# A gated cross-attention and FFN block: quantised row tiles of the first block transposed by DMA, merged exponentials, and halved tiles at the stage ends

## The chip, the cores and the metric

The kernel runs on one core of one Trainium2 chip. The metric is the device time of one execution in microseconds (us), the median of several runs. A profile is the trace of one execution; its span is the time from the first to the last instruction on the core.

## The reference, cut to what matters

There are two residual steps on x (2 x 2048 rows of 512). The first is additive cross-attention to 77 text rows per batch: for every row and every text position a tanh over 512 features, and a weighted sum of them. The second is an FFN whose activations and weights are rounded to 8-bit integers; the two activation scales are the maximum over a whole tensor, so everything before them must be finished before the first value can be scaled.

```python
x = x + tanh(g_xattn) * xattn(layernorm(x), ctx)
x = x + tanh(g_ffn) * ffn(layernorm(x))

# xattn
h   = tanh(txt_proj[:, None, :, :] + feat_proj[:, :, None, :] + b)   # rows x 77 x 512
rho = einsum('bftd,d->bft', h, w) + (1 - q_mask) * NEG
att = softmax(rho)
txt_h = einsum('bft,btd->bfd', att, ctx)
out = tanh(txt_h . Wcw + bcw) * features + tanh(txt_h . Wcb + bcb)

# ffn; quant(v) = clip(round(v / scale), -128, 127) * scale, scale from max|v| of the whole tensor
xq   = quant(x)
h    = quant(silu(xq @ Wg.T) * (xq @ Wu.T))
out  = h @ Wd.T
```

## The kernel before, in words

The engines run programs written out by hand, and semaphores tie them together; nothing is scheduled by a tool. An engine works off its instructions in order, so an instruction that waits holds up all that stand behind it on that engine. SyncE (SP) issues nearly all DMAs, from one queue.

**The tanh stage.** The work of the attention is cut into pieces: one text position and one block of 128 features, for many rows at once. VectorE (DVE) adds the text's column to the features (`add_text`, L743), ScalarE (ACT) takes the tanh over several pieces at once (a unit, L537), TensorE (PE) reduces them with the weight vector to scores (`score`, L1118 and L1123). The sums lie in a ring of three units, so DVE can be at most three units ahead of PE. There are three parts of 308 pieces: the first batch with 2048 columns a piece (3 pieces a unit), the second batch but for its last 512 rows (1536 columns, 4 pieces a unit), and these last 512 rows (512 columns, 12 pieces a unit and two units of 4 at the end). What is to be done at which piece stands in tables such as `SHIFT_AT` and `SUMS_AT`: the scores of the batch that is finished are worked off between the pieces of the next part. For a batch `bt` and each of four column blocks `c`: PE transposes the scores, DVE subtracts the maximum (`soft_shift`), ACT takes the exponential (`exp_scores`, L530; `EXP_AFTER` says after which unit), and DVE sums the exponentials and their products (`soft_sums`, L779 to L790). The second batch's four exponentials are thus taken, and its sums made, inside the third part. DVE waits for an exponential at the head of `soft_sums`:

```python
def soft_sums(bt, c):
    n, nq = Q4 * bt + c, ROWQ[bt]
    dve.wait_ge(exp_done, n + 1)
```

In the text below the units of the third part are numbered from 0: before, units 0 to 24 have 12 pieces, and units 25 and 26 have 4.

**Between the stages.** After the last unit come the last softmax, the two gates (tanh, L544), a chain of small DVE steps to the first quantisation scale, and a maximum over the partitions by a PE transpose (L1209). PE is given dummy matmuls (`keep_warm`, L1069) in such gaps.

**The FFN's first half.** Rows are taken in 8 blocks of 512 (4 tiles of 128). ACT scales a tile to integers (`scale_x`, L557), DVE clips it (`quantise_x`, L980) into one of two buffers `xq`, and it is transposed into `xqT`. The first block's four tiles are transposed on PE (`transpose_xq`, L1220) and copied by ACT (`copy_xqT`, L563), and as each arrives PE computes the first three steps for its 128 columns (`first_rows`, L1234). All other tiles are transposed by DMA (`transpose_in`, L389), which SP issues between the loads of x (L394). Then follow the steps m = 0 to 87: gate and up product (L1257), Silu (L582), product (L1000), maximum (L1003). The maxima give the second scale.

**The FFN's second half.** ACT scales a tile of h to integers (`scale_h`, L593), DVE clips it (`clip_h`, L1016), PE multiplies (11 matmuls a tile, 32 tiles, L1274), DVE scales and adds the residual (L1030, L1033), SP stores.

Of the kernel before, what the change touches and what calls it, by code (L numbers as in the profile page):

```python
# [5 lines left out]
def flamingo_gated_block(nc, x, ctx_in, q_mask, g_xattn, g_ffn, Ws, W, w, b, Wcw, bcw, Wcb, bcb,  # L6
# [26 lines left out]
    XSLOT = 7  # L33

# [26 lines left out]
    with stack:  # L61
# [94 lines left out]
        hm = sb("hm", [P, RB * IC])  # L156
# [59 lines left out]
        xq_transposed = sem("xq_transposed")  # L216
        up_done = sem("up_done")
        xqT_ready = sem("xqT_ready")
        xqT_in = sem("xqT_in")
# [102 lines left out]
        EXP_AFTER = {UNIT_OF[at] + 1: f for at, f in SHIFT_AT.items()}  # L322
        SUMS_AT = {PER_B + at: (0, c) for c, at in enumerate((66, 76, 86, 96))}
# [11 lines left out]
        def _(sp):  # L335
# [46 lines left out]
            def transpose_in(n):  # L382
                rb, j = n // 4, n % 4
                sp.wait_ge(xq_ready, n + 1)
                if n > 4:
                    sp.wait_ge(xqT_in, 16 * (n - 4))
                if rb >= 2 and j == 0:
                    sp.wait_ge(up_done, IC * (rb - 1))
                sp.dma_start_transpose(xqT[:, rb % 2, :, j * P:(j + 1) * P], xq[:, n % 2, :]).then_inc(xqT_in, 16)  # L389

            for n in range(TILES):
# [3 lines left out]
                if n - 3 >= 4:  # L395
# [11 lines left out]
            def residual_in(n):  # L407
# [3 lines left out]
                elif n < XSLOT:  # L411
                    sp.wait_ge(up_done, IC * (RB - 1 if n < 5 else RB))
# [8 lines left out]
            for n in range(TILES):  # L421
# [7 lines left out]
                if q >= 1 and k < SPILLED and j % 2 == 0:  # L429
# [3 lines left out]
                    sp.wait_ge(hq_ready, 4 * (k + 1))  # L433
                    cut = slice(*cuts[c])
                    sp.dma_start(h_slots[:, slot2[k], cut, :], h_spill[k][:, cut, :]).then_inc(h_loaded[k], 16)
            for n in range(TILES - 2, TILES):
                store_out(sp, n)
            for s in range(3):
                sp.wait_ge(out_stored[s], 16 * len(range(s, TILES, 3)))
# [28 lines left out]
        def _(act):  # L468
# [58 lines left out]
            def exp_scores(bt, c):  # L527
                act.wait_ge(shifted, Q4 * bt + c + 1)
                es = e_sb[:, c, 0:ROWQ[bt] * KG * 32]
                nc.scalar.activation(es, es, ACT.Exp).then_inc(exp_done, 1)  # L530

            for u in range(UNIT_OF[EARLY], len(UNITS)):
# [5 lines left out]
                if u in EXP_AFTER:  # L538
                    exp_scores(*EXP_AFTER[u])
# [20 lines left out]
            def copy_xqT(n):  # L560
                rb, j = n // 4, n % 4
                act.wait_ge(xq_transposed, n + 1)
                nc.scalar.activation(xqT[:, rb % 2, :, j * P:(j + 1) * P],  # L563
                                     bankb(6 + n % 2)[:, 0:D].rearrange("p (k c) -> p k c", k=EC),
                                     ACT.Identity).then_inc(xqT_ready, 1)

            scale_x(0)
            for n in range(4):
                if n + 1 < 4:
                    scale_x(n + 1)  # L570
                copy_xqT(n)
            for rb in range(RB):
                for i in range(IC):
# [6 lines left out]
                    if m >= 2:  # L580
                        act.wait_ge(h_ready, m - 1)
                    nc.scalar.activation(sg[:, m % 2, :], bank(m % 3), ACT.Silu, scale=sgux[:, i, 0:1])\  # L582
# [21 lines left out]
            for j in range(4):  # L604
                scale_h(0, j)
# [8 lines left out]
        def _(dve):  # L614
# [175 lines left out]
            def soft_last():  # L790
# [10 lines left out]
                dve.wait_ge(exp_done, n + 1)  # L801
# [185 lines left out]
            link(v.tensor_tensor(tb[:, :], ta[:, :], mean[:, :], ALU.mult))  # L987
            link(v.scalar_tensor_tensor(resB[:, :], gate_ws[:, 1, :], tg[:, 0:1], tb[:, :], ALU.mult, ALU.subtract))
            for rb in range(RB):
                for i in range(IC):  # L990
# [7 lines left out]
                    if rb >= SLOTS and i == 0:  # L998
                        dve.wait_ge(h_stored[rb - SLOTS], 16 * NC)
# [305 lines left out]
```

## Time and profile before

| what | before |
|---|---|
| median of 3 runs | 1363.75 us (1363.37 to 1365.46) |
| the profiled execution's own time | 1363.46 us |
| its span | 1361.7 us |
| mean granted TensorE clock | 0.965 |
| busy: ACT / DVE / PE | 1243.7 us (91%) / 1171.2 us (86%) / 1120.5 us (82%) |

The busy shares are means over stages with different limits: the tanh stage runs to about 1107 us, the first half of the FFN from about 1121 to 1277 us, the second half from there to the end. A stage is read by which wait ends last in it.

### The profile page before, as it was taken

How to read it: one execution, taken by the hardware profiler on the slowest of the kernel's cores; microseconds unless marked ns; L12 is line 12 of the kernel's file. 1: busy time of each engine (PE TensorE's matmuls, PEld its weight loads, DVE VectorE, ACT ScalarE, POOL GpSimd, SP SyncE). 2: the span in 40 equal slices, each digit the busy share in tenths (PEclk: the TensorE clock that was granted, in tenths of full speed). 3: DMA queues.
4: the chain of work that ended last, by engine and by line, in shares of the span. 5: the costliest groups of instructions: out<-in, count | busy, mean ns of one | idle time of the engine just before them, and what ended most of it. 6: DMA issues, size and time to landing. Idle time of an engine off the chain costs nothing.

```text
span 1361.7 us, 17105 instructions
## 1 busy us (share of the span) xinstructions
PE 1120.5 (82%) x7029; PEld 358.1 (26%) x7051; DVE 1171.2 (86%) x1684; ACT 1243.7 (91%) x452; POOL 13.7 (1%) x32
## 2 busy tenths in 40 slices
PE   7897678788777887689798798797667689999998
PEld 5321112111122221122122122121111145444443
DVE  7988899988999998788989888777899958888776
ACT  5999999999999999999999999999999966555695
POOL 4000000000000000000000000000000000000000
PEclk9999899999888999899999999999998899999999
DMA  6000011100111001000000100000000004723195
GB/s 226 1 16 10 22 54 55 54 9 8 39 39 39 17 16 37 1 0 1 1 22 22 45 1 1 0 0 0 1 1 0 1 7 142 223 77 93 55 374 199
DMA packets 45106, 65.13 MB, mean 48 GB/s; under 512 B 19003, under 2 KB 21067, under 8 KB 45029
## 3 DMA queue, kind: packets, MB, share of 16 engines
q1 hardware_dynamic: 44128, 63.72, 14.4%
q8 instruction: 55, 0.90, 0.3%
q10 hardware_dynamic: 197, 0.32, 0.1%
q14 instruction: 22, 0.18, 0.0%
q0 software_dynamic: 704, 0.01, 0.0%
HBM read 46.20 MB, written 14.16 MB: 44 GB/s over the span
## 4 chain that ended last, share of the span: by engine, by line
ACT 78%; PE 19%; DVE 2%; issue 1%; DMA 0%; SPq 0%; DVEq 0%
ACT big L537 77%; PE ps L1257 10%; PE ps L1274 6%; PE ps L1056 1%; PE ps L1123 1%; PE ps L1234 0%; PE ps L1069 0%; ACT big L478 0%; PE ps L1045 0%; DMA wgu<-in_x_dram 0%; DVE big L1000 0%; ACT big L492 0%; ACT big L530 0%; ACT big L521 0%; DVE big L708 0%
## 5 line engine op out<-in xcount | busy, mean ns | idle before, releaser
L537 ACT ACTIVATE big<-big 128x6144 f32<-128x6144 f32 x204 | 1056.8, 5308 | 0.0
L743 DVE TENSOR_SCALAR big<-big,atxt 128x1536 f32<-128x1536 f32 (+2 forms) x915 | 795.1, 922 | 121.1 <-PE ps L1118 116.0
L1118 PE MATMUL ps<-big,wslide 128*32 128x512 f32 x4312 | 608.1, 621 | 184.3 <-ACT big L537 181.8
L1118 PEld LDWEIGHTS ps<-big,wslide 128*32 128x32 f32 x4312 | 131.9, 112 | 602.1 <-ACT big L537 308.8
L1257 PE MATMUL ps<-aux,wgu 128*128 128x512 bf16 x666 | 146.0, 379 | 0.7
L1056 PE MATMUL ps<-big,aux 128*128 128x512 f32 x256 | 141.6, 643 | 1.5 <-ACT big L478 1.2
L1123 PE MATMUL ps<-big,wslide 128*32 128x512 f32 x616 | 91.5, 713 | 38.6 <-ACT big L537 38.6
L582 ACT ACTIVATE aux<-ps,sgux 128x512 f32<-128x512 f32 x88 | 60.4, 688 | 68.8 <-PE ps L1257 65.0
L1257 PEld LDWEIGHTS ps<-aux,wgu 128*128 128x128 bf16 x680 | 66.5, 98 | 80.0
L1000 DVE SCALAR_TENSOR_TENSOR big<-ps,sgux,aux 128x512 f32<-128x512 f32 x88 | 66.0, 750 | 17.6 <-PE ps L1257 13.2
L1274 PE MATMUL ps<-wd,wgu 128*128 128x512 bf16 x344 | 75.6, 379 | 0.4
L1056 PEld LDWEIGHTS ps<-big,aux 128*128 128x128 f32 x256 | 39.3, 189 | 100.7 <-issue 98.9
L1003 DVE TENSOR_REDUCE hm<-big 128x1 f32<-128x512 f32 x88 | 60.4, 686 | 3.0
L593 ACT ACTIVATE big<-big,gmax 128x1408 int16<-128x1408 f32 x32 | 46.1, 1454 | 3.5 <-DVE gmax L963 3.5
L1123 PEld LDWEIGHTS ps<-big,wslide 128*32 128x32 f32 x616 | 21.2, 125 | 105.2 <-ACT big L537 58.8
L1274 PEld LDWEIGHTS ps<-wd,wgu 128*128 128x128 bf16 x352 | 34.4, 98 | 41.3
L1030 DVE TENSOR_TENSOR aux<-ps,aux 128x512 f32<-128x512 f32 x32 | 21.9, 684 | 14.1 <-DMA out_dram<-aux 7.9
L601 ACT ACTIVATE aux<-aux,resB,resA 128x512 f32<-128x512 f32 x32 | 25.6, 801 | 4.8 <-DVE aux L1033 4.7
L557 ACT ACTIVATE aux<-aux,ab 128x512 int16<-128x512 f32 x32 | 25.6, 803 | 3.7 <-DVE ab L970 3.7
L1069 PE MATMUL ps<-identb 128*128 128x128 bf16 x372 | 24.6, 230 | 0.3 <-DVE cols L679 0.3
L1069 PEld LDWEIGHTS ps<-identb 128*128 128x128 bf16 x372 | 23.8, 105 | 2.7 <-issue 2.1
L1033 DVE TENSOR_TENSOR aux<-aux 128x512 f32<-128x512 f32 x32 | 22.1, 692 | 1.1
(165 smaller groups left out, 404.2 us busy)
## 6 DMA issues: line engine op xcount, KB each, us to landing
aux<-in_x_dram SPq DMA_DIRECT2D x96, 256.0 KB, 2.8
out_dram<-aux SPq DMA_DIRECT2D x32, 256.0 KB, 3.3
hidden_spill<-big SPq DMA_DIRECT2D x6, 768.0 KB, 4.3
big<-hidden_spill SPq DMA_DIRECT2D x6, 768.0 KB, 6.1
wgu<-in_x_dram SPq DMA_DIRECT2D x11, 256.0 KB, 7.3
aux<-in_L_ffn_w_gate_dram SPq DMA_DIRECT2D x11, 256.0 KB, 2.6
aux<-in_L_ffn_w_up_dram SPq DMA_DIRECT2D x11, 256.0 KB, 3.0
aux<-in_L_ffn_w_down_dram SPq DMA_DIRECT2D x4, 704.0 KB, 4.0
```

Source lines behind the costliest of these rows:

```text
L537: nc.scalar.activation(unit, unit, ACT.Tanh).then_inc(tanh_done, 1)
L582: nc.scalar.activation(sg[:, m % 2, :], bank(m % 3), ACT.Silu, scale=sgux[:, i, 0:1])\
L593: nc.scalar.activation(h_int[:, slot2[q], :, j, 0:P], part, ACT.Copy, scale=gmax[:, 3:4]).then_inc(hu_ready, 1)
L743: v.tensor_scalar(ring[:, place(p)], src, atxt[:, e, bt * T + t:bt * T + t + 1], None, ALU.add).then_inc(sums_ready, 1)
L1000: v.scalar_tensor_tensor(h_slots[:, rb % SLOTS, i, :], bank(3 + m % 3), sgux[:, i, 1:2], sg[:, m % 2, :], ALU.mult, ALU.mult).then_inc(h_r ...
L1003: v.tensor_reduce(hm[:, m:m + 1], h_slots[:, rb % SLOTS, i, :], AX, ALU.max, apply_absolute_value=True).then_inc(dve_step, 1)
L1056: last = mm(bank(FB[n % 2]), w_sb[:, k, e * P:(e + 1) * P], xnT[:, k, part * 512:(part + 1) * 512], start=(k == 0), stop=(k == EC - 1), sk ...
L1069: mm(bank(to)[:, 0:P], identb[:, :], identb[:, :], start=True, stop=True)
L1118: last = mm(bank(k)[32 * part:32 * part + 32, :], wslide[:, e, 31 - g:63 - g], unit[:, part * 512:(part + 1) * 512], start=(e == 0 and g = ...
L1123: last = mm(bank(LB)[32 * j:32 * j + 32, :], wslide[:, e, 31 - g:63 - g], unit, start=(e == 0 and g == 0), stop=True, skip_group_check=True)
L1257: last = mm(bank(3 * g + m % 3), wgu8[:, 2 * k + g, i * P:(i + 1) * P], xqT[:, rb % 2, k, :], start=(k == 0), stop=(k == EC - 1))
L1274: last = mm(bank(n % 6), hq[:, q % 2, i, j * P:(j + 1) * P], wd[:, i, :], start=(i == 0), stop=(i == IC - 1))
```

## The change

Seven edits. (1) The first block's tiles are transposed by DMA as well; the PE transposes and the ACT copies go, and each of the four tiles of a block has a semaphore of its own, so that SP no longer waits for a transpose before it issues the next. (2) Each batch's four exponentials become one, after the unit that held the last of the four; the first batch's sums move from pieces 66, 76, 86, 96 to 80, 88, 96, 104 of the second part, and the second batch's sums stay. (3) The third part ends with units of 8, 8 and 4 pieces instead of 12, 4 and 4, and 16 dummy matmuls stand before each of the three units 22, 23 and 24 instead of 30 before one. (4) The first gate has its own signal. (5) The last step of the FFN's first half, m = 87, is computed in two halves of 256 columns. (6) The first tile of the second half is scaled and clipped in two parts of 5 and 6 blocks, and 42 dummy matmuls stand ahead of it instead of 60. (7) The last tile is computed, added and stored in two halves of 256 columns.

```diff
+    HALVES = (slice(0, 256), slice(256, 512))
+    FEW = 5
-    for stage, sizes in enumerate(([3] * (STAGE // 3) + [STAGE % 3], [4] * (STAGE // 4), [12] * (STAGE // 12) + [4] * 2)):
+    for stage, sizes in enumerate(([3] * (STAGE // 3) + [STAGE % 3], [4] * (STAGE // 4), [12] * (STAGE // 12 - 1) + [8, 8, 4])):
...
-        EXP_AFTER = {UNIT_OF[at] + 1: f for at, f in SHIFT_AT.items()}
-        SUMS_AT = {PER_B + at: (0, c) for c, at in enumerate((66, 76, 86, 96))}
+        EXP_AFTER = {UNIT_OF[at] + 1: bt for at, (bt, c) in SHIFT_AT.items() if c == Q4 - 1}
+        SUMS_AT = {PER_B + at: (0, c) for c, at in enumerate((80, 88, 96, 104))}
         SUMS_AT.update({LAST + at: (1, c) for c, at in enumerate((180, 204, 228, 252))})
...
                 sp.wait_ge(xq_ready, n + 1)
-                if n > 4:
-                    sp.wait_ge(xqT_in, 16 * (n - 4))
                 if rb >= 2 and j == 0:
                     sp.wait_ge(up_done, IC * (rb - 1))
-                sp.dma_start_transpose(xqT[:, rb % 2, :, j * P:(j + 1) * P], xq[:, n % 2, :]).then_inc(xqT_in, 16)
+                sp.dma_start_transpose(xqT[:, rb % 2, :, j * P:(j + 1) * P], xq[:, n % 2, :]).then_inc(xqT_in[j], 16)
...
-                if n - 3 >= 4:
+                if n >= 3:
                     transpose_in(n - 3)
...
-            def exp_scores(bt, c):
-                act.wait_ge(shifted, Q4 * bt + c + 1)
-                es = e_sb[:, c, 0:ROWQ[bt] * KG * 32]
+            def exp_scores(bt):
+                act.wait_ge(shifted, Q4 * (bt + 1))
+                es = e_sb[:, :, 0:ROWQ[bt] * KG * 32]
                 nc.scalar.activation(es, es, ACT.Exp).then_inc(exp_done, 1)
...
             for c in range(2):
-                last = nc.scalar.activation(gate_ws[:, c, :], num[:, c, :], ACT.Tanh, bias=scal[:, 4 + c:5 + c])
-            last.then_inc(ws_ready, 1)
+                nc.scalar.activation(gate_ws[:, c, :], num[:, c, :], ACT.Tanh, bias=scal[:, 4 + c:5 + c])\
+                  .then_inc(ws_ready, 1)
...
-            scale_x(0)
             for n in range(4):
-                if n + 1 < 4:
-                    scale_x(n + 1)
-                copy_xqT(n)
+                scale_x(n)
...
-            for j in range(4):
+            for chunks in (slice(0, FEW), slice(FEW, IC)):
+                nc.scalar.activation(h_int[:, slot2[0], chunks, 0, 0:P], h_slots[:, slot2[0], chunks, 0:P], ACT.Copy,
+                                     scale=gmax[:, 3:4]).then_inc(hu_ready, 1)
+            for j in range(1, 4):
                 scale_h(0, j)
...
             def soft_sums(bt, c):
                 n, nq = Q4 * bt + c, ROWQ[bt]
-                dve.wait_ge(exp_done, n + 1)
+                dve.wait_ge(exp_done, bt + 1)
...
                 dve.wait_ge(xu_ready, n + 1)
-                if 2 <= n < 6:
-                    dve.wait_ge(xq_transposed, n - 1)
-                if n >= 6:
-                    dve.wait_ge(xqT_in, 16 * (n - 5))
+                if n >= 2:
+                    dve.wait_ge(xqT_in[(n - 2) % 4], 16 * ((n - 2) // 4 + 1))
...
+                    if m == RB * IC - 1:
+                        for n, rows in enumerate(HALVES):
+                            dve.wait_ge(silu_done, m + 1 + n)
+                            dve.wait_ge(up_done, m + 1 + n)
+                            v.scalar_tensor_tensor(h_slots[:, rb % SLOTS, i, rows], bank(3 + (m + n) % 3)[:, rows],
+                                                   sgux[:, i, 1:2], sg[:, m % 2, rows], ALU.mult, ALU.mult)\
+                             .then_inc(h_ready, 1)
+                            dve.wait_ge(h_ready, m + 1 + n)
+                            v.tensor_reduce(hm[:, m + n:m + n + 1], h_slots[:, rb % SLOTS, i, rows], AX, ALU.max,
+                                            apply_absolute_value=True).then_inc(dve_step, 1)
...
+                    if n == TILES - 1:
+                        dve.wait_ge(x1_ready, n + 1)
+                        for h, cols in enumerate(HALVES):
+                            dve.wait_ge(down_done, n + 1 + h)
+                            v.tensor_tensor(y[:, n % 3, cols], bank((n + h) % 6)[:, cols], scol[:, cols], ALU.mult)\
+                             .then_inc(y_scaled, 1)
...
-                if p == UNITS[-3][0]:
-                    keep_warm(30, 0)
+                if p in (UNITS[-5][0], UNITS[-4][0], UNITS[-3][0]):
+                    keep_warm(16, 0)
                 score(p)
...
-            keep_warm(34)
+            keep_warm(64)
...
-                pe.wait_ge(xqT_ready, t + 1)
+                pe.wait_ge(xqT_in[t], 16)
...
-            transpose_xq(0)
-            for t in range(1, BTL):
-                transpose_xq(t)
-                first_rows(t - 1)
-            first_rows(BTL - 1)
+            for t in range(BTL):
+                first_rows(t)
...
-            keep_warm(60)
+            keep_warm(42)
```

On ACT, in the third part: L530 (now L532) is the exponential, L537 (now L539) the tanh of a unit. Before:

```order
L537 ACTIVATE big<-big 128x6144 [waits sums_ready] x69
L530 ACTIVATE big<-big 128x288 [waits shifted]
L537 ACTIVATE big<-big 128x6144 [waits sums_ready]
L530 ACTIVATE big<-big 128x288 [waits shifted]
L537 ACTIVATE big<-big 128x6144 [waits sums_ready] x3
L530 ACTIVATE big<-big 128x288 [waits shifted]
L537 ACTIVATE big<-big 128x6144 [waits sums_ready]
L530 ACTIVATE big<-big 128x288 [waits shifted]
L537 ACTIVATE big<-big 128x6144 [waits sums_ready] x11
L537 ACTIVATE big<-big 128x2048 [waits sums_ready] x2
```

And now:

```order
L539 ACTIVATE big<-big 128x6144 [waits sums_ready] x74
L532 ACTIVATE big<-big 128x4x288 [waits shifted]
L539 ACTIVATE big<-big 128x6144 [waits sums_ready] x10
L539 ACTIVATE big<-big 128x4096 [waits sums_ready] x2
L539 ACTIVATE big<-big 128x2048 [waits sums_ready]
```

The first three exponentials have moved behind five more units, to the place that the fourth had with its neighbours; ten units of 12 pieces follow where eleven did.

On SP, from the fourth load of x on: L394 (now L392) is a load, L389 (now L387) a transpose of a quantised tile. Before:

```order
L394 DMA aux<-in_x_dram 128x512 [waits xu_ready] x5
L389 DMA_TRANSPOSE aux<-aux 128x4x128 [waits xq_ready]
L394 DMA aux<-in_x_dram 128x512 [waits xu_ready]
L389 DMA_TRANSPOSE aux<-aux 128x4x128 [waits xqT_in,xq_ready]
L394 DMA aux<-in_x_dram 128x512 [waits xu_ready]
```

And now:

```order
L392 DMA aux<-in_x_dram 128x512 [waits xu_ready]
L387 DMA_TRANSPOSE aux<-aux 128x4x128 [waits xq_ready]
L392 DMA aux<-in_x_dram 128x512 [waits xu_ready]
L387 DMA_TRANSPOSE aux<-aux 128x4x128 [waits xq_ready]
L392 DMA aux<-in_x_dram 128x512 [waits xu_ready]
L387 DMA_TRANSPOSE aux<-aux 128x4x128 [waits xq_ready]
L392 DMA aux<-in_x_dram 128x512 [waits xu_ready]
L387 DMA_TRANSPOSE aux<-aux 128x4x128 [waits xq_ready]
```

Four loads that stood in a row now each have a transpose behind them, and no transpose waits for the one before.

## Rows read from the trace of the kernel before

**Rows 1.** The profile's page, part 4: shares of the chain that ended last, by engine.

```profile
ACT 78%; PE 19%; DVE 2%; issue 1%; DMA 0%; SPq 0%; DVEq 0%
```

**Rows 2.** Groups by line and shape: count, busy us and mean ns, idle before.

```profile
L537 ACT ACTIVATE big<-big 128x6144 f32<-128x6144 f32 x201 | 1049.9, 5349 | 0.0
...
L743 DVE TENSOR_SCALAR big<-big,atxt 128x512 f32<-128x512 f32 x308 | 123.5, 480 | 5.0 <-PE ps L1123 2.8 <-PE ps L1118 2.2
...
L1000 DVE SCALAR_TENSOR_TENSOR big<-ps,sgux,aux 128x512 f32<-128x512 f32 x88 | 66.0, 750 | 17.6 <-PE ps L1257 13.2 <-ACT aux L582 3.1
...
L1003 DVE TENSOR_REDUCE hm<-big 128x1 f32<-128x512 f32 x88 | 60.4, 686 | 3.0
```

**Rows 3.** The chain that ended last, in order: start us, us, what.

```profile
620.92 0.41 ACT big L530
...
1046.10 0.33 ACT big L530
...
1046.43 52.18 ACT big L537 x10
```

**Rows 4.** DVE's timeline in the third part: start us, us, instruction, count.

```profile
1041.82 0.75 DVE L779 TENSOR_TENSOR aux<-big,crow 128x576 f32<-128x576 f32 x1
...
1043.70 9.59 DVE L743 TENSOR_SCALAR big<-big,atxt 128x512 f32<-128x512 f32 x24
...
1077.89 20.66 DVE L743 TENSOR_SCALAR big<-big,atxt 128x512 f32<-128x512 f32 x52
```

**Rows 5.** The timeline of ACT and PE at the tanh stage's end.

```profile
1056.70 50.71 ACT L537 ACTIVATE big<-big 128x6144 f32<-128x6144 f32 x11
...
1098.65 4.48 PE L1123 MATMUL ps<-big,wslide 128*32 128x512 f32 x24 [2.44 <-ACT big L537]
...
1103.06 1.85 PE L1069 MATMUL ps<-identb 128*128 128x128 bf16 x30
...
1104.84 4.50 PE L1123 MATMUL ps<-big,wslide 128*32 128x512 f32 x40
```

**Rows 6.** One stretch of it by engine: busy us, then PEclk, DMA share, GB/s.

```profile
1099.00:1100.00 1.00, 1.00 (x8) 0.22 (x4) 0.00 (x0) 1.00 (x1) 0.00 (x0) 0.50 0.00 0
```

**Rows 7.** The timeline from the gates to the FFN's first steps.

```profile
1115.07 0.53 ACT L544 ACTIVATE gate_ws<-soft,scal 128x32 f32<-128x32 f32 x2 [2.42 <-DVE soft L934]
...
1115.63 0.19 DVE L945 TENSOR_TENSOR ta<-gate_ws,tgr 128x32 f32<-128x32 f32 x1 [0.60 <-ACT gate_ws L544]
...
1119.44 2.06 PE L1069 MATMUL ps<-identb 128*128 128x128 bf16 x34
...
1120.78 1.52 ACT L557 ACTIVATE aux<-aux,ab 128x512 int16<-128x512 f32 x2 [3.67 <-DVE ab L970]
...
1121.63 0.29 DVE L980 TENSOR_SCALAR aux<-aux 128x512 bf16<-128x512 int16 x1 [0.74 <-ACT aux L557]
...
1123.14 1.51 PE L1234 MATMUL ps<-aux,wgu 128*128 128x128 bf16 x24
...
1126.28 2.84 PE L1234 MATMUL ps<-aux,wgu 128*128 128x128 bf16 x48
```

**Rows 8.** SP's timeline in the first block: issue of a load and of a transpose.

```profile
1137.68 0.58 SPq L394 DMA_DIRECT2D aux<-in_x_dram  x1
1139.40 1.20 SPq L389 DMA_TRANSPOSE aux<-aux  x1
...
1143.52 0.33 SPq L394 DMA_DIRECT2D aux<-in_x_dram  x1
```

**Rows 9.** The 28 transposes of L389: from issue to landing.

```profile
DMA to landing us min/median/max: 2.4/2.4/4.3
```

**Rows 10.** The chain between the FFN's halves, and at the end.

```profile
1276.78 0.70 DVE hm L1003
...
1278.39 3.35 PE ps L1069 x60
...
1358.48 0.69 DVE aux L1033
```

More of the change, by code:

```diff
@@ L215, in flamingo_gated_block @@
         xq_ready = sem("xq_ready")
-        xq_transposed = sem("xq_transposed")
         up_done = sem("up_done")
-        xqT_ready = sem("xqT_ready")
-        xqT_in = sem("xqT_in")
+        xqT_in = [sem(f"xqT_in{k}") for k in range(4)]
         gate_done = sem("gate_done")
@@ L999, in _ @@
                         dve.wait_ge(h_stored[rb - SLOTS], 16 * NC)
+                    if m == RB * IC - 1:
+                        for n, rows in enumerate(HALVES):
+                            dve.wait_ge(silu_done, m + 1 + n)
[6 more added lines that the diff above has]
+                                            apply_absolute_value=True).then_inc(dve_step, 1)
+                            steps[0] += 1
+                        break
                     v.scalar_tensor_tensor(h_slots[:, rb % SLOTS, i, :], bank(3 + m % 3), sgux[:, i, 1:2],
@@ L1017, in clip_h @@
                                 ALU.max, ALU.min).then_inc(hq_ready, 1)
-            for j in range(4):
+            for n, chunks in enumerate((slice(0, FEW), slice(FEW, IC))):
+                dve.wait_ge(hu_ready, n + 1)
+                v.tensor_scalar(hq[:, 0, chunks, 0:P], h_int[:, slot2[0], chunks, 0, 0:P], -QMAX - 1.0, QMAX,
+                                ALU.max, ALU.min).then_inc(hq_ready, 1)
+            for j in range(1, 4):
                 clip_h(0, j)
@@ L1256, in _ @@
                         for k in range(EC):
+                            if m == RB * IC - 1:
+                                break
                             last = mm(bank(3 * g + m % 3), wgu8[:, 2 * k + g, i * P:(i + 1) * P],
                                       xqT[:, rb % 2, k, :], start=(k == 0), stop=(k == EC - 1))
-                        last.then_inc(up_done if g else gate_done, 1)
+                        if m < RB * IC - 1:
+                            last.then_inc(up_done if g else gate_done, 1)
+            m = RB * IC - 1
+            for n, rows in enumerate(HALVES):
+                for g in range(2):
+                    pe.wait_ge(silu_done if g == 0 else h_ready, m - 2 + n)
+                    for k in range(EC):
+                        last = mm(bank(3 * g + (m + n) % 3)[:, rows], wgu8[:, 2 * k + g, (IC - 1) * P:IC * P],
+                                  xqT[:, (RB - 1) % 2, k, rows], start=(k == 0), stop=(k == EC - 1))
+                    last.then_inc(up_done if g else gate_done, 1)
             keep_warm(12)
@@ L1276, in _ @@
                     last.then_inc(down_done, 1)
+            for h, cols in enumerate(HALVES):
+                pe.wait_ge(y_scaled, TILES - 6 + h)
+                for i in range(IC):
+                    last = mm(bank((TILES - 1 + h) % 6)[:, cols], hq[:, (RB - 1) % 2, i, 3 * P:4 * P], wd[:, i, cols],
+                              start=(i == 0), stop=(i == IC - 1))
+                last.then_inc(down_done, 1)
 _INS = ['x', 'ctx_1024', 'mask_BxS2_ik0', 'g_xattn', 'g_ffn', 'L0_xattn_Ws', 'L0_xattn_W', 'L0_xattn_w',
```

57 lines of the change are left out of this document (29 added, 28 removed).

## The prediction

> **What bounds the kernel now.** I read the chain that ended last first. ACT holds 78% of it [rows 1]: nearly all of that is the tanh stage, where the 201 units of 6144 columns stand back to back with no idle time ahead of them [rows 2]. Ten units in a row take 52.18 us, so one takes 5.22 us [rows 3]. In this stage a microsecond taken off ACT is a microsecond gained, and whatever leaves ACT without sums is a microsecond lost. Then I read DVE's timeline where the change moves a wait (the third part), the tail of the stage on PE, the handover to the FFN row by row, and the two places where the chain goes through DVE between and after the FFN's halves. Inside the halves PE is the bound and the change does nothing to its work, so a shift at their start goes through to the end.
>
> **Edit 2, the merged exponentials: what ACT saves.** On the chain a 384-column exponential takes 0.41 us and a 288-column one 0.33 us [rows 3]; that is 0.09 us fixed and 0.83 ns a column, the slope of the tanh units too. One of 4 x 384 columns takes 1.37 us in place of 1.64, one of 4 x 288 takes 1.05 us in place of 1.32: together 0.54 us less on ACT.
>
> **What it makes DVE wait for.** The first batch's sums were moved back: their last one starts 24 pieces, six units, after the first, and the first stands after piece 80, four units past the exponential's unit 16. The ring lets DVE reach piece 80 only when PE has used unit 16, later than the exponential that follows tanh 16 at once. I see no wait there. Four sums and one weight job in 24 pieces is dense, but DVE starts with about two units in hand; I put it at 0.
>
> The second batch's sums were not moved. The first, before piece 180 of the third part, used to need only the exponential behind unit 8; now it needs the merged one behind unit 13. In the trace DVE reaches that place at 1041.82 [rows 4]. The last exponential of before starts on the chain at 1046.10, the end of tanh 13 [rows 3]. In the changed kernel tanh 13 ends 0.27 us (first batch) and 3 x 0.33 us (three exponentials gone) earlier, at 1044.84, and the merged exponential at 1045.89. So DVE stands still for some 4 us with the adds of unit 15 behind the wait, and only unit 14 is ready for ACT in that time.
>
> How much of that reaches ACT? From its first sums at 1041.82 DVE is continuously busy to the adds of unit 21, which start at 1077.89 [rows 4]: 36.07 us for four sums (1.88 us each: 1041.82 to 1043.70) and 72 adds (24 in 9.59). The twelfth add of unit 21 is done 11 x 0.397 + 0.48 us later ([rows 2] has the 480 ns), at 1082.74. ACT wants unit 21 at 1046.43 + 7 x 5.218 = 1082.96 [rows 3]. So before DVE had 0.2 us in hand at that place, having lost 1.88 + 24 x 0.4 - 10.44 = about 1 us of its lead with every sum. After the wait the same 40.92 us of DVE work starts at 1045.93, and unit 21 is ready at 1086.85 instead of 1082.74. ACT starts it at 1086.9, 3.93 us later than before, and loses another 0.13 us because a tanh that waited doesn't overlap its predecessor's end (5349 ns for one against 5218 a unit). In pieces: a stop of about 1.8 us before unit 15 and three of about 1 us before units 17, 19 and 21, 4.6 us in all, less the 0.54 saved. From there on DVE needs 4.8 us a unit and ACT 5.22, so nothing more is lost. **Term A: +4.06 us** at ACT's last tanh. It needs only that DVE comes to the wait before 1045.9.
>
> **Edit 3, the tail.** Before, ACT ends at 1056.70 + 50.71 = 1107.41 and PE's scores at 1104.84 + 4.50 = 1109.34 [rows 5]. PE was late for two reasons: unit 23's twelve pieces ran at the half clock (4.48 us; the granted clock was 0.50 there [rows 6]), and 30 dummies took 1.85 us after them. The columns and the number of units of the new tail are the same, so ACT ends at 1111.47. Its 20 last pieces in 4.50 us give 0.225 us a piece. PE does unit 23 from 1102.7 to 1105.5 at the full clock, 16 dummies, unit 24 by 1108.3, unit 25 from 1109.7, and the last 4 pieces from 1111.5 to 1112.4: 3.08 us later than before. **Term B: -0.98 us** (bounds -1.1, if the last unit costs no more than its pieces, and 0 at the half clock for the last unit).
>
> **Edit 4.** The two gate tanhs take 0.53 us together [rows 7]; DVE's chain can start after the first. **Term C: -0.24 us** (0.2 to 0.27).
>
> **Edit 1, the first block.** I count from the start of the first `scale_x`, 1120.78 [rows 7]. Before, a tile is transposed on PE and copied by ACT after its clip, the first PE steps start at +2.36 (1123.14) and the last of the four ends at 1126.28 + 2.84, that is +8.34. Now: the first clip is done at +1.14 (1121.63 + 0.29). SP has by then issued the load that became free at +0.84. A transpose takes 1.20 us to issue and a load 0.33 to 0.58 [rows 8], and they alternate, so the four transposes start every 1.20 + 0.57 + 0.08 = 1.85 us, from +1.2: the last at +6.75. This is slower than PE's 1.42 us for a tile's 24 matmuls (2.84 / 2), so SP sets the pace. A transpose lands 2.4 us after its issue in the median, up to 4.3 [rows 9]. Here each has 256 KB of x just ahead of it on the same queue, so I take 3.0. The two `xq` buffers don't bind: the fourth clip waits for the second transpose, landed at +6.05. The last tile is there at +9.75, its steps end at +11.2. **Term D: +2.9 us.** From below: loads at 0.33 and landing at 2.4 give 1.2 + 3 x 1.61 + 2.4 + 1.47 = +9.9, a loss of 1.6. From above: 4.3 for every landing makes the clips bind, the last transpose goes out at +7.7 and the steps end at +13.5, a loss of 5.1. The further transposes keep their places; the dropped wait on the one before takes nothing off the path, because the next block's tiles were in time already: PE has no idle there.
>
> The Trainium skill (VectorE: DVE Perf Modes, "Rules for kernel authors") says to transpose 128 x 128 on TensorE where a PSUM destination will do, and by DMA otherwise, and its table of the three paths has 390 ns against 1309 ns. By this difference paid once, as an estimate, the first block would lose 0.9 us and the sum would be 2 us lower; the trace agrees in sign, and its 2.4 us to landing is longer than the table's figure.
>
> **Edit 5, the last step in halves.** DVE has the product (750 ns) and the maximum (686 ns) of step 86 to finish [rows 2], 1.47 us that end about 0.2 us ahead of PE's last matmul. A DVE operation takes 0.19 us for 32 columns [rows 7] and 0.69 for 512, 1.04 ns a column; so two products of 256 columns (483 ns) and two maxima (420 ns) are 1.7 to 1.9 us in place of 1.5. What the overlap with PE gains, the fixed costs take: **0** (-0.03 to +0.22).
>
> **Edit 6.** After the PE transpose of the maximum, 60 dummies take 3.35 us on the chain [rows 10]; 18 fewer are 18 x 0.056 = 1.0 us. The first part of the tile (5 of 11 blocks) is clipped some 0.3 us before PE gets there, the second part half a microsecond before PE wants it. **Term E: -1.03 us.**
>
> **Edit 7.** At the end the chain has a scaling and an addition of 0.69 us each, up to 1359.17, and then 2.5 us of storing to the span's end at 1361.7 [rows 10]. By the same slope, halves of 256 columns cost 0.27 us less each, -0.54; the 128 KB store I put at 0.3 us less (0 to 0.6, about the share of the 2.5 us that moves bytes). PE's 22 half-width matmuls cost 0.03 more. **Term F: -0.8 us.**
>
> **The sum.** 4.06 - 0.98 - 0.24 + 2.9 + 0 - 1.03 - 0.8 = +3.9 us. The profiled execution took 1363.46 us, 1.76 us of it around the span, and lies 0.29 us under the median. On its own time the sum gives 1367.4; with half of that offset I say **1367.5 us**.
>
> **Rivals.**
> - *DVE isn't stopped, or ACT doesn't feel it: no change.* The place is the wait before piece 180. If DVE came there after 1045.9, or had 4.6 us of lead over ACT at unit 15 besides, term A would be -0.54 and the sum -0.7: 1362.8. For it: DVE is 86% busy over the kernel, and the ring holds three units. Against it: DVE came at 1041.82, and had 0.2 us left at unit 21. Chance 0.13.
> - *The clock.* The dummies before the first block's steps start at 1119.44 (34 in 2.06 us [rows 7]); 64 end at about +2.5, the first tile lands at +4.2, so PE waits 1.7 us there and then works 1.42 us in every 1.85. After a wait of 2.44 us a burst of scores ran at 1.2 GHz, 0.50 of the full 2.4 [rows 5, 6]. The same in the last two tiles would add 1.4 to 2.8 us, in the last 20 pieces up to 3: 1369 to 1371. Against it: in the gaps of the handover before, the clock stayed at the full level. The Trainium skill (TensorE: Matmul & The Clock Gate, Part 1) calls the slow clock the default state that activity releases; by that, the dummies are what holds it off. Chance 0.14.
> - *The DMA transposes cost little.* Every landing at 2.4 and loads at 0.33, with 0.3 us more won at the store: 1365.4, within 0.2%. Chance 0.10.
> - My own sum, 1366 to 1368.6: 0.63.
>
> **Numbers.** 0.2% of the median, 2.7 us, is about what a measurement of this kernel can tell from no change: slower begins at 1366.5. My own case lies above it but for a tenth; the clock case wholly; the no-stop case and the cheap transposes lie within, with a little of the first below 1361. That makes slower 0.68, the same 0.28, faster 0.04. The range of 8 in 10 runs from 1364.9 to 1369.6: it leaves out most of the no-stop case and the worst of the clock.
>
> **What the profile will show.** Term A right: DVE idle about 4 us before the first 576-column product of the third part, released by ACT's L532, and ACT's tanh with four stops of 1.8, 1, 1 and 1 us released by DVE's add. Wrong: ACT without idle there. Term B: ACT's last tanh to PE's last score 1 us or less, at full clock. Term D: transposes on SP every 1.85 us and PE waiting for DMA before each of the four groups of 24 matmuls; the fourth ends about 11.2 us after the first `scale_x`. Terms E and F: 42 dummies, and about 0.9 us from the last matmul to the end of the last add. Most harmful to the forecast would be a landing far from 3 us, or a DVE that comes to its wait later than I read.

## The result

The changed kernel takes 1369.27 us in the median (six runs, 1368.77 to 1370.79), the kernel before 1363.56 us beside it: 1.0044 times as long, 95% interval 1.0034 to 1.0054, so 5.7 us slower. The forecast was 1367.5 us with a range from 1364.9 to 1369.6. The profiled execution of the changed kernel took 1369.28 us, its span 1367.2 us against 1361.7, at a mean granted clock of 0.970.

**The tanh stage.** ACT's timeline of the changed kernel, from the merged exponential to the stage's last tanh (start, length, line, count, idle time before it and who ended it):

```profile
1044.21 1.36 ACT L532 ACTIVATE big<-big 128x1152 f32<-128x1152 f32 x1
1045.26 5.53 ACT L539 ACTIVATE big<-big 128x6144 f32<-128x6144 f32 x1
1052.36 10.55 ACT L539 ACTIVATE big<-big 128x6144 f32<-128x6144 f32 x2 [1.58 <-DVE big L744]
1063.76 10.55 ACT L539 ACTIVATE big<-big 128x6144 f32<-128x6144 f32 x2 [0.84 <-DVE big L744]
1075.14 10.54 ACT L539 ACTIVATE big<-big 128x6144 f32<-128x6144 f32 x2 [0.84 <-DVE big L744]
1086.53 24.57 ACT L539 ACTIVATE big<-big 128x6144 f32<-128x6144 f32 x6 [0.85 <-DVE big L744]
```

And DVE's timeline of the changed kernel, at the wait before piece 180 and at the first step behind the last scores:

```profile
1045.60 0.76 DVE L780 TENSOR_TENSOR aux<-big,crow 128x576 f32<-128x576 f32 x1 [4.87 <-ACT big L532]
...
1112.44 0.75 DVE L794 TENSOR_SCALAR big<-ps,neg_last 128x512 f32<-128x512 f32 x1 [6.85 <-PE ps L1149]
```

DVE stands still for 4.87 us until the merged exponential ends, and ACT, which had no stop here before [rows 2], has four: before units 15, 17, 19 and 21, 4.11 us in all. Its last tanh ends at 1086.53 + 24.57 = 1111.10, 3.69 us later than before [rows 5], though the chain of tanhs had begun 0.38 us earlier.

**The handover and the first block.** PE's timeline of the changed kernel: the last units of scores, and the first block's four groups of 24 matmuls.

```profile
1102.35 2.78 PE L1149 MATMUL ps<-big,wslide 128*32 128x512 f32 x24 [1.24 <-ACT big L539]
1105.07 1.07 PE L1095 MATMUL ps<-identb 128*128 128x128 bf16 x16
1106.06 1.92 PE L1149 MATMUL ps<-big,wslide 128*32 128x512 f32 x16
1109.36 2.87 PE L1149 MATMUL ps<-big,wslide 128*32 128x512 f32 x24 [1.37 <-ACT big L539]
...
1127.71 1.50 PE L1251 MATMUL ps<-aux,wgu 128*128 128x128 bf16 x24 [1.85 <-DMA aux<-aux]
1129.83 3.13 PE L1251 MATMUL ps<-aux,wgu 128*128 128x128 bf16 x48 [0.62 <-DMA aux<-aux]
1135.01 1.51 PE L1251 MATMUL ps<-aux,wgu 128*128 128x128 bf16 x24 [2.06 <-DMA aux<-aux]
```

And SP's issues of the changed kernel there (L392 a load, L387 a transpose):

```profile
1124.66 1.30 SPq L387 DMA_TRANSPOSE aux<-aux  x1
1126.01 0.57 SPq L392 DMA_DIRECT2D aux<-in_x_dram  x1
1126.63 1.19 SPq L387 DMA_TRANSPOSE aux<-aux  x1
1127.87 0.58 SPq L392 DMA_DIRECT2D aux<-in_x_dram  x1
1128.49 1.20 SPq L387 DMA_TRANSPOSE aux<-aux  x1
1129.73 0.58 SPq L392 DMA_DIRECT2D aux<-in_x_dram  x1
1130.35 1.20 SPq L387 DMA_TRANSPOSE aux<-aux  x1
```

In this timeline PE waits for a landing three times (the 48 matmuls of the second and third group stand in one row). Counted from the first scaling, at 1123.45, the last transpose is issued at +6.90 and the block's last group ends at 1136.52, that is +13.07; before it was +8.34 [rows 7]. The first three landings took 2.9, 3.2 and 2.9 us, the fourth 4.6. What stands out beside it is a packet of another queue. The DMA view of the changed kernel, first of the stretch from 1132.4 to 1132.6, two microseconds after that issue (queue, kind, packets, MB, time of the packets as a share of 16 engines' time), then of the issues from 1130.2 to 1131 (us to landing at the end):

```profile
q1 hardware_dynamic: 159, 0.04, 521.4%
q8 instruction: 1, 0.02, 29.2%
...
aux<-in_x_dram SPq DMA_DIRECT2D x1, 256.0 KB, 4.6
aux<-aux SPq DMA_TRANSPOSE x1, 4.6
```

One 16 KB packet of the instruction queue starts in this stretch, and the packets of SP's queue that start in it take, for the length of the stretch, five times as long in sum as those at 1130.3 (521% against 106%). The whole run has 56 such packets.

**Between and after the FFN's halves.** The chain that ended last in the changed kernel (start, length, engine, line), from the transpose of the maximum ahead of the second half to the last addition, answers to [rows 10]:

```profile
1285.43 0.33 PE ps L1285
1285.76 2.35 PE ps L1095 x42
1288.11 73.60 PE ps L1301 x341
1361.71 2.42 PE ps L1307 x22
...
1364.61 0.43 DVE aux L1053
```

And the same two places in the kernel before, beside [rows 10]:

```profile
1278.06 0.33 PE ps L1262
...
1281.79 10.74 PE ps L1274 x49
...
1357.33 0.39 PE ps L1274
```

From the PE transpose of the maximum (1285.43) to the second half it is 2.68 us, 1.05 less than before (1278.06 to 1281.79). The last scaling and addition are halves of 0.44 and 0.43 us; from PE's last matmul to the end of the last addition it is 0.92 us where it was 1.46, and from there to the end of the span 2.18 us where it was 2.48: 0.84 us less in all.

### The profile page after: what moved, and what is told of

Same layout as the page of the kernel before. It is cut to its first block, busy times and chain, and to the rows that moved or that the text cites. A ratio compares the mean times of both kernels' runs of the same rounds, so it can differ in the third digit from the quotient of the medians.

```text
span 1367.2 us, 17184 instructions
## 1 busy us (share of the span) xinstructions
PE 1116.7 (82%) x7084; PEld 358.3 (26%) x7084; DVE 1170.9 (86%) x1689; ACT 1242.2 (91%) x444; POOL 14.1 (1%) x32
## 4 chain that ended last, share of the span: by engine, by line
ACT 75%; PE 17%; DVE 5%; DMA 1%; issue 1%; SPq 0%; DVEq 0%
ACT big L539 74%; PE ps L1271 11%; PE ps L1301 5%; DVE big L744 2%; DMA wgu<-in_x_dram 1%; DVE bn L662 0%; DMA aux<-aux 0%; ACT big L494 0%; DMA aux<-in_x_dram 0%; SPq L338 0%; PE ps L1149 0%; DVE wgu L670 0%; DVE aux L780 0%; DVE block_sums L786 0%; ACT big L523 0%
## 5 line engine op out<-in xcount | busy, mean ns | idle before, releaser
L539 ACT ACTIVATE big<-big 128x6144 f32<-128x6144 f32 x204 | 1056.6, 5336 | 4.1 <-DVE big L744 4.1
```

The costliest lines, as they stand in the source:

```text
L539: nc.scalar.activation(unit, unit, ACT.Tanh).then_inc(tanh_done, 1)
```

## The experiments

Each was measured beside the kernel before, whose median was between 1363.01 and 1363.28 us; the ratios are to that kernel's runs. A line of three dots in a diff stands for parts left out.

**The sums two units later.**

```diff
-SUMS_AT.update({LAST + at: (1, c) for c, at in enumerate((180, 204, 228, 252))})
+SUMS_AT.update({LAST + at: (1, c) for c, at in enumerate((204, 228, 252, 276))})
```

> The changed kernel with the second batch's four sums moved 24 pieces (two units) back, before pieces 204, 228, 252 and 276. My theory: the 4.87 us in which DVE stands still come from its waiting, before piece 180, for an exponential that ACT now does only behind unit 13; two units later DVE gets there about 1051, after that exponential's end at 1045.6, so it does not wait, ACT's four stops (1.58, 0.84, 0.84, 0.85 us) vanish and the 0.54 us saved by the merge stays: 4.1 to 4.6 us less than the changed kernel, 1364.7 to 1365.2 us. Rival: the four sums of 1.88 us cost DVE its lead wherever they stand; then the stops move to units 19 to 25 and the time stays within 1 us of 1369.3.

1365.88 us (11 runs, 1363.93 to 1367.12), 1.0016 (1.0007 to 1.0025). ACT's timeline of this kernel has no stop left:

```profile
1045.06 61.22 ACT L539 ACTIVATE big<-big 128x6144 f32<-128x6144 f32 x13
```

Its last tanh ends at 1106.28, 4.82 us earlier than in the changed kernel, 4.6 without the 0.2 by which it is ahead at unit 14. So the stops do not move along with the sums: they come from the wait. But the time fell by only 3.4 us in the median. In the profiled run the rest went in the first block and just behind it. PE's timeline of this kernel, the fourth group:

```profile
1130.22 2.08 PE L1251 MATMUL ps<-aux,wgu 128*128 128x128 bf16 x24 [2.06 <-DMA aux<-aux]
```

And its windows there (stretch, length, PE's busy time, granted clock, DMA share, GB/s):

```profile
1129.00:1131.00 2.00, 0.78 (x14) 0.99 0.42 126
1131.00:1133.00 2.00, 1.78 (x16) 0.50 0.00 0
1133.00:1135.00 2.00, 2.00 (x8) 0.65 0.33 68
```

Behind the same wait of 2.06 us that left the clock at 1.00 in the profiled run of the changed kernel, it fell to half here, and the 24 matmuls took 2.08 us in place of 1.51.

**The first block on PE again.** The transposes, ACT's copies and the 34 dummies of before, with the other edits kept:

```diff
...
-                if n >= 3:
+                if n - 3 >= 4:
                     transpose_in(n - 3)
...
-            for t in range(BTL):
-                first_rows(t)
+            transpose_xq(0)
+            for t in range(1, BTL):
+                transpose_xq(t)
+                first_rows(t - 1)
+            first_rows(BTL - 1)
```

> The changed kernel with the first block alone as it was: PE transposes, ACT copies them back, 34 dummies ahead of them; the semaphores of the other blocks stay as changed. My theory: the transfers cost the whole 4.74 us by which the first block ends later than before (13.08 us from the first scaling to the block's last matmul in place of 8.34): the block ends at +8.3 to +8.5 again, and the time is 1364.5 us (1364.2 to 1365). Rival: part of the 4.74 us is not the transfers' but the changed start around them (the exponentials' later end, another order on the queue), and would stay: 1366 or more.

1364.74 us (11 runs), 1.0010 (1.0001 to 1.0019): 4.5 us less than the changed kernel. The first scaling starts at 1123.71 and PE's last two groups of the first block are

```profile
1129.21 2.84 PE L1274 MATMUL ps<-aux,wgu 128*128 128x128 bf16 x48
```

that is an end at +8.34, to the hundredth what it was before. All of the block's loss comes from the way over DMA.

**Both.** The two edits above together.

> Both at once: sums two units later and the first block on PE. If the two costs lie one behind the other on the path, they add: 1369.3 - 4.6 - 4.7 = 1360.0 us (1359.8 to 1360.6), faster than both kernels by what the tail, the gate signal, the fewer dummies and the halves at the end give back (0.80 + 0.21 + 1.05 + 0.91 us). Rival: they share a cover, and the sum is less than the parts: 1361.5 or more.

1359.89 us (9 runs, 1359.27 to 1360.64), 0.9974 (0.9965 to 0.9984): faster than both kernels. Against the version with the first block on PE alone the later sums are worth 4.85 us, against 4.5 at ACT's last tanh in the two profiles (1111.35 and 1106.81).

**The merged exponentials alone, on the kernel before.**

```diff
-        EXP_AFTER = {UNIT_OF[at] + 1: f for at, f in SHIFT_AT.items()}
-        SUMS_AT = {PER_B + at: (0, c) for c, at in enumerate((66, 76, 86, 96))}
+        EXP_AFTER = {UNIT_OF[at] + 1: bt for at, (bt, c) in SHIFT_AT.items() if c == Q4 - 1}
+        SUMS_AT = {PER_B + at: (0, c) for c, at in enumerate((80, 88, 96, 104))}
...
```

> The kernel before with the merged exponentials alone (the first batch's sums moved back as in the change, the second's not). My theory: the wait before piece 180 costs by itself what it costs in the changed kernel, 4.07 us at ACT's last tanh, with nothing given back: 1367.6 us (1367.0 to 1368.0), ACT with stops of about 1.6, 0.85, 0.85 and 0.85 us. Rival: the changed unit sizes at the stage's end or other edits have a part in the stops, and alone the merge costs less than 2.5 us, under 1366.

1366.47 us (9 runs), 1.0025 (1.0015 to 1.0034): 3.2 us, less than expected, though ACT has the same four stops (1.58, 0.85, 0.84, 0.85 us) and ends 3.8 us later than before. The difference lies on PE. Its last units of scores in this kernel, with the old tail:

```profile
1097.26 4.40 PE L1123 MATMUL ps<-big,wslide 128*32 128x512 f32 x24 [2.43 <-ACT big L537]
1102.47 2.78 PE L1123 MATMUL ps<-big,wslide 128*32 128x512 f32 x24 [0.81 <-ACT big L537]
1105.19 1.85 PE L1069 MATMUL ps<-identb 128*128 128x128 bf16 x30
1107.69 4.66 PE L1123 MATMUL ps<-big,wslide 128*32 128x512 f32 x40 [0.65 <-ACT big L537]
```

Here the slow unit (4.40 us for 24) is the last but one of twelve pieces; before, it was the last one [rows 5, 6]. So it is 1.34 us from ACT's last tanh to DVE's first step instead of 2.15, with the tail unchanged. That puts a question to term B, which two later runs take up.

**The instruction packet moved.**

```diff
+                if p in (UNITS[-10][0], UNITS[-9][0], UNITS[-8][0]):
+                    keep_warm(28 if p == UNITS[-10][0] else 30, 0)
```

> The changed kernel with 88 more dummy matmuls, 28 to 30 in each of three 2.4 us pauses of TensorE in the third part, where they hold nothing up. They move the place in TensorE's instruction stream at which a 16 KB packet of the instruction queue moves: such packets come about every 128 matmuls, and the one at 1132.5 of the changed kernel should come 40 matmuls later. First theory: that packet holds up the fourth transpose, which landed 4.6 us after its issue; then it lands after about 3.0 us, TensorE's last group of the first block starts 1.6 us earlier, and the time is 1367.6 us. Rival: the loads of x ahead of it on the queue do it (four of 256 KB in 6 us); then it lands after 4.2 to 4.6 us still, and the time stays at 1369.3 us.

1367.68 us (5 runs, 1367.18 to 1368.64), 1.0034 (1.0021 to 1.0046). The packet comes between 1135.6 and 1135.8, behind the block, and nothing lands late: 3.0, 3.0, 2.9 and, for the issues from 1130.2 to 1131,

```profile
aux<-in_x_dram SPq DMA_DIRECT2D x1, 256.0 KB, 2.9
aux<-aux SPq DMA_TRANSPOSE x1, 2.9
```

The loads ahead of it are the same as in the changed kernel, SP's issues stand within 0.03 us of there, and PE goes through all four groups without a wait that the timeline shows:

```profile
1127.80 7.15 PE L1253 MATMUL ps<-aux,wgu 128*128 128x128 bf16 x96 [1.92 <-DMA aux<-aux]
```

Median, landing and block end (1134.95 for 1136.52) all fall by about 1.6 us.

**The packet earlier.** The changed kernel with 24 dummies more in one pause.

```diff
+                if p == UNITS[-8][0]:
+                    keep_warm(24, 0)
```

> The changed kernel with 24 dummies more in the tanh stage: the instruction packet comes 24 matmuls earlier in the first block, about 1130 to 1131 in place of 1132.5. Theory of the packet: the third transpose, issued about 1128.5, now lands after 4 us or more (2.9 in the changed kernel), the fourth lands right behind it, and the time is 1368.5 to 1369.3 us. Theory of the loads: the third lands after 2.9 us and the fourth after 4.6, as before.

1369.83 us (5 runs, 1369.54 to 1372.13), 1.0056 (1.0044 to 1.0069). The packet comes at 1131.2, two microseconds after the third transpose's issue, and now the third lands after 5.2 us and the fourth after 4.5. The DMA view for the issues from 1129.2 to 1129.8:

```profile
q1 hardware_dynamic: 423, 0.11, 82.8%
...
aux<-aux SPq DMA_TRANSPOSE x1, 5.2
```

So the packet's delay goes with the packet. The time is above what was expected. The granted clock fell to 0.50 here, too (1130 to 1132), after PE had waited 2.00 us for the first tile, but that cost nothing in this profile. PE's timeline of this kernel:

```profile
1128.57 4.47 PE L1253 MATMUL ps<-aux,wgu 128*128 128x128 bf16 x48 [2.00 <-DMA aux<-aux]
1134.42 2.85 PE L1253 MATMUL ps<-aux,wgu 128*128 128x128 bf16 x48 [1.39 <-DMA aux<-aux]
```

The slow groups end at 1133.04, and PE still waits 1.39 us for the third tile; the block ends 13.10 us after the first scaling (1124.17), where it was 13.07. In this execution the chain of tanhs began 0.71 us later than in the changed kernel's; whether that explains the median is not shown.

**The loads behind the transposes.**

```diff
...
+                if n not in (5, 6):
+                    load(n)
                 if n >= 3:
                     transpose_in(n - 3)
+                if n == 6:
+                    load(5)
+                    load(6)
```

> The changed kernel with the loads of x tiles 5 and 6 issued behind the fourth transpose and no longer ahead of the third and the fourth. The fourth clip waits for the second transpose's landing either way, so the fourth is issued at about the same time. Theory of the loads: with 512 KB less ahead of it, it lands after 2.4 to 2.9 us, the third too, and the block ends 1.7 to 2.2 us earlier: 1367.1 to 1367.6 us. Theory of the instruction packet: it still falls on the fourth transpose, which lands after 4 us or more: 1368.5 to 1369.3 us.

1368.36 us (5 runs, 1367.78 to 1369.64), 1.0039 (1.0027 to 1.0052), between the two expectations. The third transpose, with no load just ahead of it, lands after 2.4 us in place of 2.9. The fourth goes out at 1130.2 on an almost idle queue (two packets in 0.2 us) and still takes 3.7; the packet comes at 1131.2. The DMA view of 1130.2 to 1130.4:

```profile
q1 hardware_dynamic: 2, 0.00, 0.4%
...
aux<-aux SPq DMA_TRANSPOSE x1, 3.7
```

So a load ahead costs some 0.5 us (2.9 against 2.4), and the packet here 1.3 (3.7 against 2.4).

**A wait filled.** The kernel with the later sums, and 30 dummies behind the third group.

```diff
                 first_rows(t)
+                if t == BTL - 2:
+                    keep_warm(30)
```

> The kernel with the sums two units later, and 30 dummies behind the third group of the first block, in the 2.06 us in which TensorE waits for the fourth tile. That kernel's time lay between 1363.9 and 1367.1 us; in its profiled run (1366.15 us) the granted clock fell to 0.50 behind this wait and stayed there to 1134. Theory: the wait, by no work at all of TensorE, lets the clock fall in some executions, and the low clock is the upper part of that spread; with dummies in the wait the clock stays at 1.00, and the time is 1364.4 us with a spread of about 1 us. Rival: the spread has another source (the transfers themselves); then it stays, with a median near 1365.9 us.

1364.75 us (11 runs, 1363.80 to 1366.03), 1.0014 (1.0005 to 1.0022). In its profile the clock stays at 1.00, the median is 1.1 us lower and the spread 2.2 us in place of 3.2: in the direction of the theory, but not a clean answer, since the packet moved as well (1126.6, 7.4 us behind the first scaling where it was 9.0) and the fourth tile landed after 3.6 us.

**Filled and moved.** The 30 dummies of the run before and the 88 that moved the packet, together.

> The kernel of the run before, with the 88 dummies in the tanh stage as well that move the instruction packet off the fourth transpose. If all three losses are separate (the stops, the packet, the clock), it takes 1364.4 - 1.6 = 1362.8 us, about 0.5 us less than the kernel before the change, and still 2.9 us more than the version with the first block on PE, by SP's pace of 1.85 us a tile. Rival: the 30 dummies now stand in the way of the fourth tile, which lands 1.6 us earlier: 1363.5 us or more.

1363.90 us (11 runs), 1.0007 (0.9998 to 1.0016). No transpose lands late (2.9, 3.0, 2.9, 3.1 us), but the rival was right: the fourth tile is there at 1125.28 + 3.1 = 1128.4, and the 30 dummies hold its group back to 1129.42. PE's timeline of this kernel:

```profile
1127.75 1.84 PE L1095 MATMUL ps<-identb 128*128 128x128 bf16 x30
1129.42 1.50 PE L1253 MATMUL ps<-aux,wgu 128*128 128x128 bf16 x24
```

Even without that 1.0 us the DMA version would stand 3 us behind the one with PE transposes.

**The old tail.** The fastest version with the units and dummies of before at the stage's end.

```diff
-[12] * (STAGE // 12 - 1) + [8, 8, 4]
+[12] * (STAGE // 12) + [4] * 2
...
```

> The faster version (sums later, first block on PE) with the tail of the tanh stage as it was before: units of twelve to the end and two of four, 30 dummies at one place. First theory: the new tail is worth what the forecast gave it, 0.8 to 1 us from ACT's last tanh to the last score, so without it 1360.7 to 1360.9 us. Rival, from the kernel with the merged exponentials alone, where that stretch shrank by 0.8 us with the old tail because its last unit of twelve ran at the full clock: the stretch hangs on where the clock falls and not on the units; then 1359.9 us, no change.

1360.22 us (11 runs, 1359.74 to 1361.81), 0.9981 (0.9972 to 0.9990): 0.3 us more than with the new tail, within what the intervals can't tell apart.

**The new tail alone, on the kernel before.**

```diff
-[12] * (STAGE // 12) + [4] * 2
+[12] * (STAGE // 12 - 1) + [8, 8, 4]
...
-                if p == UNITS[-3][0]:
-                    keep_warm(30, 0)
+                if p in (UNITS[-5][0], UNITS[-4][0], UNITS[-3][0]):
+                    keep_warm(16, 0)
```

> The kernel before with the tail of the tanh stage alone as changed (units of 12, 8, 8, 4, and 16 dummies at three places). Theory of the clock: in the kernel before the last unit of twelve scores ran at the half clock; the new tail, with dummies ahead of the last units, keeps the clock up, ACT's last tanh to the last score shrinks by 0.8 us, 1362.2 to 1362.6 us. Rival, from the version with the old tail, which lost only 0.3 us: in most executions the last unit runs at the full clock anyway: 1363.0 us.

1362.89 us (11 runs), 1.0001 (0.9992 to 1.0010): no change that can be measured. In its profile ACT's last tanh ends at 1107.36 and DVE's first step starts at 1108.69, 1.33 us later. That interval is 1.33 or 1.34 us in the other profiles with the new tail, and with the old one 1.34 in the two kernels with merged exponentials, 2.15 in the kernel before and again 2.15 in the next run's. In these profiles the new tail saves 0.8 us where the half clock falls on the last unit of twelve, and nothing where it falls elsewhere. The medians (0.15 and 0.3 us) suggest that it often falls elsewhere, but no run shows how often.

**The FFN's ends alone, on the kernel before.** Edits 5, 6 and 7 with the separate semaphores of the later tiles; all else as before. Of the diff above, for example:

```diff
-            keep_warm(60)
+            keep_warm(42)
```

> The kernel before with the halves at the FFN's stage ends alone (the last step in halves, the first tile of the second half in two parts with 42 dummies ahead, the last tile's products, additions and stores in halves) and a semaphore for each tile of a block. By the profile of the changed kernel: 0 + -1.05 + -0.91 us and 0.1 for TensorE's half-width matmuls, 1361.4 us (1361.2 to 1361.8). Rival: part of these differences was won only because the tiles came later in the changed kernel, and alone they give less than 1.2 us: over 1362.1.

1361.21 us (11 runs), 0.9987 (0.9978 to 0.9996): 1.8 us less, as the terms say.

## Why the prediction came out as it did

The direction and the main mechanism were right, and the median lay inside the range, 1.8 us above the point and 0.3 below the upper end; two of the six runs (1369.67 and 1370.79) lay beyond it. One term carries nearly all of the 1.8 us.

- **Term A (+4.06).** Right in place and size: DVE idle 4.87 us (some 4 were said), stops of 1.58, 0.84, 0.84 and 0.85 us (1.8 and three of 1), +4.07 at ACT's last tanh: 3.69 there, and 0.38 us by which the chain of tanhs began earlier in this execution. Shown by experiment: with the sums two units later the stops vanish, 4.85 us with the first block on PE.
- **Term B (-0.98).** In the profiles -0.80: it is 1.13 us from ACT's last tanh to PE's last score (1112.23) where it was 1.93. Taken alone it is 0.15 to 0.3 us in the medians, which can't be told from nothing. The step that was too sure is "PE was late for two reasons: unit 23's twelve pieces ran at the half clock": that is so in the profiles of the kernel before and of the FFN's ends alone, but with the merged exponentials and the old tail the slow unit had already moved.
- **Term C (-0.24).** -0.21: DVE's first step behind the last scores to the first scaling is 11.01 us (1112.44 to 1123.45) where it was 11.22.
- **Term D (+2.9).** The step that failed: "Here each has 256 KB of x just ahead of it on the same queue, so I take 3.0" was applied to all four landings. It held for three (2.9, 3.2, 2.9). The fourth took 4.6, and with it the term is +4.73. The rest stood: SP's pace of 1.85 us, the last issue at +6.75 (6.90). The 4.3 us of [rows 9] was taken as a bound if every landing were so slow; it belongs to one transpose, issued at 1203.45 in the kernel before, and a packet of the instruction queue started 2 us after that issue. So it was the sign of a separate event, which falls on one or two transposes. Of the first block's 28 transposes in the seven profiles that have them, those in flight when such a packet started took 3.6 to 5.2 us but for one of 3.1, and all others 2.4 to 3.2. A packet is not the only thing that lengthens a landing: in later blocks of the kernel before two took 3.8 us with none. "The two `xq` buffers don't bind" held, but with little to spare: the fourth clip waited for the second landing (+6.3) and ended at +6.72, 0.2 us before the transpose went out.
- **Edit 5 (0), term E (-1.03), term F (-0.8).** 0, -1.05 and -0.84; alone on the kernel before, together, -1.8. Of term F, no row ahead of the forecast had a price for the smaller store; it came to 0.3 us, as guessed.
- **The rivals.** *DVE isn't stopped* was wrong. *The clock* did not show in the profiled run of the changed kernel, but it did at the named place, after the named kind of wait, in two of its variants: in the one with the later sums it took 1.7 us, by which the span fell less than ACT's last tanh, and in the one with the earlier packet nothing, since PE had to wait for the next tile anyway. *The DMA transposes cost little* was wrong: PE's way, put back, gains 4.5 us. (Its sum was not right either: term D at 1.6 in place of 2.9 and 0.3 us more at the store give 1365.9 and not 1365.4, still within 0.2%.) The Trainium skill (VectorE: DVE Perf Modes, "Rules for kernel authors") prefers TensorE for a 128 x 128 transpose where the result may go to PSUM, and the run agrees. The 0.9 us that the forecast estimated from the Trainium skill's table is less than the 4.73 us that the block lost, which are SP's issue time and the landings.

The terms as the profiles give them, -0.38 + 4.07 - 0.80 - 0.21 + 4.73 + 0 - 1.05 - 0.84, and 0.1 us that PE's second half took longer, make +5.6, and the spans differ by 5.5 to 5.6.

## What to carry to other kernels

Merging small operations on one engine moves the moment at which the first result is there to the moment of the last; the consumer's place in its own queue has to move with it, and here a table entry two units later was worth 4.85 us. A chain of transfers that stands alone between two engines cost its issue pace and its slowest landing here, not the median landing; PE, idle in that gap anyway, did the same work 4.5 us sooner. An edit that fixes a slow burst seen in one profile should be timed alone: if the slow clock falls elsewhere in another execution, there is nothing to win there.

## What was unexpected of the hardware

A 16 KB packet of the instruction queue (56 in the run, whose 7084 matmuls make that about one for every 127) can hold up data transfers that are in flight: a transpose of 128 KB on an almost empty queue took 3.7 us with it and 2.4 without, on a busy one 4.5 to 5.2 against 2.9, though one took only 3.1 with it. By what way it does so, no run shows. The Trainium skill (Runtime: NRT & Kernel Launch, "Instruction fetch mechanics") says that instructions come in 16 KiB blocks of 256 and that crossing a block is mostly hidden; the size agrees with the rows, and so does the spacing (127 matmuls with their weight loads are 254 instructions); for the DMA queue beside it the crossing is not hidden, by up to 2.3 us (5.2 against 2.9). What sets the packet's moment is only partly clear: 88 and 24 dummies ahead moved it by +3.2 and -1.9 us, but so did 30 dummies behind the place (-1.6), and another order of loads (-1.4), which I did not foresee.

After a wait of 2.06 us at the same place of the same PE program, the granted clock stayed at 1.00 in the changed kernel's profile and fell to 0.50 in that of the kernel with the later sums. PE's windows of the changed kernel, to be set beside those of the other:

```profile
1133.00:1135.00 2.00, 0.00 (x0) 1.00 0.47 126
1135.00:1137.00 2.00, 1.99 (x27) 1.00 0.01 1
```
